# A recurrent block's eighteen-slot schedule: two PSUM rings of two banks become one of four, and steps change slots

## The diff under test

The two rings become one ring of four banks, and its items are taken in the order of the table. For the number of items to divide by four and a bank to hold one item, two steps are split: `h` now fills two banks with one half each (the halves for the first four mixes and for the fifth), emptied one by one, and `ut` fills a bank for each sequence. The matmuls and the elementwise instructions stay the same except that the copy of `ut` becomes two. Five groups of entries in the table move: `ut` from slot 6 to slot 2; `gn_mean` behind `n1` and `g0x` in slot 3; `gate` from slot 7 to slot 8, behind `a1`; `td` from slot 11 to slot 8 and `w` from 12 to 11; `k0` from slot 8 to slots 9 and 10, cut in two halves, with `k1` from slots 9 and 10 to 11 and 12. Of the rings, every use of `P_`, `pP`, `F_`, `pF` becomes `R_`, `pR`; these replacements are left out below.

```diff
     SLOTS_OF = [
         [("e", "fv0"), ("l", "v0x"), ("p", "x2")],
         [("e", "fv1"), ("l", "v0y"), ("l", "u"), ("p", "stats")],
-        [("l", "v1"), ("p", "whiten")],
-        [("f", "gn_mean"), ("p", "n1"), ("l", "g0x")],
+        [("l", "v1"), ("l", "ut"), ("p", "whiten")],
+        [("p", "n1"), ("l", "g0x"), ("f", "gn_mean")],
         [("p", "shift"), ("l", "g0y"), ("f", "gn_var"), ("l", "g1x")],
         [("l", "g1y"), ("p", "h"), ("f", "gn_div")],
-        [("l", "ut"), ("p", "a0")],
-        [("f", "gate"), ("p", "a1")],
-        [("p", "k0")],
-        [("f", "o0"), ("p", "k1x")],
-        [("f", "o1"), ("p", "k1y")],
-        [("p", "td"), ("f", "stats")],
-        [("p", "w"), ("f", "whiten"), ("p", "b0")],
+        [("p", "a0")],
+        [("p", "a1")],
+        [("f", "gate"), ("p", "td")],
+        [("f", "o0"), ("p", "k0x")],
+        [("f", "o1"), ("p", "k0y")],
+        [("p", "w"), ("f", "stats"), ("p", "k1x")],
+        [("p", "k1y"), ("f", "whiten"), ("p", "b0")],
         [("f", "n2"), ("p", "b1"), ("p", "m4")],
         [("f", "shift"), ("p", "r0")],
         [("p", "r1"), ("f", "fk0")],
...
-        if name in ("h", "td", "u", "ut"):
+        if name in ("td", "u"):
             return [((name, 0), who)]
-        if name in ("n1", "w", "m4", "gn", "n2"):
+        if name in ("n1", "h", "ut", "w", "m4", "gn", "n2"):
             return [((name, h), who) for h in range(2)]
...
-    p_items, f_items = ([item for kind, step in table if kind in kinds for item in fills(kind, step)] for kinds in ("pl", "fe"))
+    items = [item for kind, step in table for item in fills(kind, step)]
...
-        pP, pF = (ctx.enter_context(nc.psum_tensor("b_p" + n, [P, 2, 512], F32)) for n in "PF")
+        pR = ctx.enter_context(nc.psum_tensor("b_pR", [P, RING, 512], F32))
...
-        P_, F_, S_ = ring_of("p", p_items), ring_of("f", f_items), ring_of("s", s_items, banks=1)
+        R_, S_ = ring_of("r", items, banks=RING), ring_of("s", s_items, banks=1)
...
                 elif s == "h":
                     pe.wait_ge(loaded_k.sem, loaded_k.seen)
                     pe.wait_ge(*u0_ready(i, 1))
-                    bank = fill(pe, P_, pP, i, "h", 0)
                     for k, (lo, size) in enumerate(((0, 4 * DM), (4 * DM, DM))):
+                        bank = fill(pe, R_, pR, i, "h", k)
                         for c in range(KC):
-                            mm = nc.tensor.matmul(bank[0:size, k * TOK:k * TOK + TOK], w1[:, c, lo:lo + size], u0[:, c, :], start=(c == 0), stop=(c == KC - 1))
-                    mm.then_inc(*P_.filled.up())
+                            mm = nc.tensor.matmul(bank[0:size, 0:TOK], w1[:, c, lo:lo + size], u0[:, c, :], start=(c == 0), stop=(c == KC - 1))
+                        mm.then_inc(*R_.filled.up())
...
                 elif s == "ut":
-                    bank = fill(pe, P_, pP, i, "ut", 0, moved=[("u", 0)])
                     for g in range(G):
-                        mm = nc.tensor.transpose(bank[:, g * P:g * P + P], uT[:, g * T:g * T + T], ident[:, :])
-                    mm.then_inc(*P_.filled.up())
+                        bank = fill(pe, R_, pR, i, "ut", g, moved=[("u", 0)])
+                        nc.tensor.transpose(bank[:, 0:P], uT[:, g * T:g * T + T], ident[:, :]).then_inc(*R_.filled.up())
```

More of the change, by code:

```diff
@@ L856, in phase_b @@
                    z_ready, xk_ready, xr_ready, squared, x4_ready, gn_step] + ln_step + var_ready + rstd_ready + xn_ready + first_set + shifted
-        for ring in (P_, F_, S_):
+        for ring in (R_, S_):
             signals += [ring.filled] + list(ring.emptied.values())
@@ L874, in skip @@
             def skip(at, kind, step):
-                ring = P_ if kind in "pl" else F_
+                ring = R_
                 mine = [name for name, w in fills(kind, step) if who in ("pe", w)]
@@ L929, in load @@
                     wait(xn_ready[0].all(i + -1))
-                    wait(P_.full(i + -1, "w", 1))
+                    wait(R_.full(i + -1, "w", 1))
                 sp.dma_start(x1g[:, :, :], x1_v[:, bass.ds(i.times(G), G), :]).then_inc(*y_loaded.up(16))
@@ L1026, in project @@
                     pe.wait_ge(*xn_ready[0].all(i))
-                    turned(P_, pP, i, "n1", xn[0])
+                    turned(R_, pR, i, "n1", xn[0])
                 elif s == "h":
@@ L1045, in project @@
                             if m:
-                                mm.then_inc(*P_.filled.up())
+                                mm.then_inc(*R_.filled.up())
                 elif s == "m4":
                     for h in range(2):
-                        bank = fill(pe, P_, pP, i, s, h, moved=[("h", 0)])
+                        bank = fill(pe, R_, pR, i, s, h, moved=[("h", 1)])
                         for m in range(2):
@@ L1063, in project @@
                     pe.wait_ge(*xm_ready(i, 4))
-                    bank = fill(pe, P_, pP, i, "td", 0)
+                    bank = fill(pe, R_, pR, i, "td", 0)
                     for c in range(KC):
                         mm = nc.tensor.matmul(bank[0:DD, 0:TOK], td1[:, c, :], xm[1][:, c, :], start=(c == 0), stop=(c == KC - 1))
-                    mm.then_inc(*P_.filled.up())
+                    mm.then_inc(*R_.filled.up())
                 elif s == "w":
                     for h in range(2):
-                        bank = fill(pe, P_, pP, i, "w", h, moved=[("td", 0)])
+                        bank = fill(pe, R_, pR, i, "w", h, moved=[("td", 0)])
                         for m in range(2):
@@ L1073, in project @@
                             mm = nc.tensor.matmul(bank[:, m * TOK:m * TOK + TOK], td2[:, at:at + P], th, start=True, stop=True)
-                        mm.then_inc(*P_.filled.up())
+                        mm.then_inc(*R_.filled.up())
                 elif s == "u":
-                    bank = fill(pe, P_, pP, i, "u", 0)
+                    bank = fill(pe, R_, pR, i, "u", 0)
                     pe.wait_ge(*ruk_ready(i, 1))
@@ L1094, in scan @@
                         pe.wait_ge(*r_split(i, g + 1))
[L1095 removed]
+                        pe.wait_ge(*R_.out(i, "k", 1))
                     else:
@@ L1108, in scan @@
                     if g == 0:
-                        pe.wait_ge(*P_.out(i, "v", 1))
+                        pe.wait_ge(*R_.out(i, "v", 1))
                     for c in range(KC):
@@ L1172, in project @@
                 elif s == "n1":
-                    affine_norm(P_, pP, i, 0, xm_ready)
+                    affine_norm(R_, pR, i, 0, xm_ready)
                 elif s == "h":
-                    bank = take(act, P_, pP, i, "h", 0)
                     for k, tile in enumerate((hid[:, :], hid4)):
-                        ins = nc.scalar.activation(tile, bank[0:tile.shape[0], k * TOK:k * TOK + TOK], ACT.Tanh)
-                    ins.then_inc(*P_.emptied["act"].up())
+                        bank = take(act, R_, pR, i, "h", k)
+                        nc.scalar.activation(tile, bank[0:tile.shape[0], 0:TOK], ACT.Tanh).then_inc(*R_.emptied["act"].up())
                 elif s[0] in "kr":
                     h = int(s[1])
-                    bank = take(act, P_, pP, i, s[0], h)
+                    bank = take(act, R_, pR, i, s[0], h)
                     if h == 0 and s[0] == "k" and (i + -2).exists():
@@ L1187, in project @@
                     nc.scalar.activation(dst[:, 2 * h:2 * h + 2, :], bank.rearrange("p (m n) -> p m n", m=2), ACT.Copy)\
-                        .then_inc(*P_.emptied["act"].up())
+                        .then_inc(*R_.emptied["act"].up())
                 elif s == "td":
-                    bank = take(act, P_, pP, i, "td", 0)
-                    nc.scalar.activation(th, bank[0:DD, 0:TOK], ACT.Tanh).then_inc(*P_.emptied["act"].up())
+                    bank = take(act, R_, pR, i, "td", 0)
+                    nc.scalar.activation(th, bank[0:DD, 0:TOK], ACT.Tanh).then_inc(*R_.emptied["act"].up())
                 elif s == "w":
                     for h in range(2):
-                        bank = take(act, P_, pP, i, "w", h)
+                        bank = take(act, R_, pR, i, "w", h)
                         for m in range(2):
@@ L1197, in project @@
                             ins = nc.scalar.activation(wT[par][:, c, :], bank[:, m * TOK:m * TOK + TOK], ACT.Exp, bias=col("L2_xattn_time_decay", c))
-                        ins.then_inc(*P_.emptied["act"].up())
-                    act.wait_ge(*P_.out(i, "w", 1))
+                        ins.then_inc(*R_.emptied["act"].up())
+                    act.wait_ge(*R_.out(i, "w", 1))
                     for h in range(2):
@@ L1203, in project @@
                     g = int(s[1])
-                    bank = take(act, P_, pP, i, "v", g)
+                    bank = take(act, R_, pR, i, "v", g)
                     if g == 0 and (i + -2).exists():
@@ L1207, in project @@
                     nc.scalar.activation(v_pad[par][:, g, :, :].rearrange("p n (z j) -> p n z j", j=HD)[:, :, 0:3:2, :],
```

(56 more changed lines are left out.)

41 lines of the change are left out of this document (20 added, 21 removed).

## The computation

```python
xa = _ln(x, ln1_w, ln1_b)
sx = concatenate([state[:, 1:2] - xa[:, :1], xa[:, :-1] - xa[:, 1:]], axis=1)
xxx = tanh((xa + sx * maa_x) @ maa_w1).reshape(b, l, 5, DM)           # DM = 32
xxx = einsum('blfd,fde->blfe', xxx, maa_w2)
xk, xw, xv, xr, xg = split(xa[:, :, None] + sx[:, :, None] * (maa_stack + xxx))
w = exp(-exp(time_decay + tanh(xw @ td_w1) @ td_w2))                  # per head, 32 heads of 16
r, k, v, g = xr @ Wr.T, xk @ Wk.T, xv @ Wv.T, silu(xg @ Wg.T)
def step(s, rkvw):                                                     # over the 128 tokens
    a = k_t[..., :, None] * v_t[..., None, :]
    out = einsum('bhi,bhij->bhj', r_t, u * a + s)
    return a + w_t[..., :, None] * s, out
og = group_norm(out) * gn_w + gn_b
x1 = x + (og * g) @ Wo.T
xc = _ln(x1, ln2_w, ln2_b)
xk2, xr2 = xc + sx2 * ffn_maa_k, xc + sx2 * ffn_maa_r
return x1 + sigmoid(xr2 @ Wfr.T) * (square(relu(xk2 @ Wfk.T)) @ Wfv.T)
```

## The kernel as it stood

| | |
|---|---|
| median of 3 runs | 4952.09 us (4950.98 to 4964.63) |
| the profiled execution | 4954.79 us, its span 4953.1 us |
| granted TensorE clock, mean of the span | 0.931 |
| busy, of the span | PE 86%, PE weight load 53%, DVE 45%, ACT 32%, POOL 28% |
| the recurrent block | about 1125 to 3130 us of the span; PE busy 1691.74 us in it, granted clock 0.91 |
| one turn in its steady part (2000 to 2120 us) | PE busy 105.66 us, DVE 71.20, ACT 39.92, POOL 49.10 |

### Its profile

The page is one execution under the profiler, slowest core; times in us unless marked ns, Lnnn a source line. Parts: engine busy times, 40 slices in busy tenths (PEclk is TensorE's granted clock), DMA queues, the critical chain, the costliest instruction groups (busy, mean ns, idle before and its releaser), DMA issues. The chain is left out here.

```text
span 4953.1 us, 76449 instructions
## 1 busy us (share of the span) xinstructions
PE 4257.4 (86%) x29408; PEld 2619.6 (53%) x29408; DVE 2205.2 (45%) x2561; ACT 1588.5 (32%) x3441; POOL 1388.4 (28%) x1124
## 2 busy tenths in 40 slices
PE   7999999966788888888888886688979898988989
PEld 5666666634556666666565664444444444444444
DVE  4655566634566665555566654313040313223130
ACT  2545554542233333333333332222131313132131
POOL 2333333323444444333444431111020201011010
PEclk8999999987899999999999998899989898999999
DMA  2111111102000000000000000300000000000000
GB/s 91 60 62 62 59 55 63 54 29 102 19 29 26 23 23 23 23 23 23 23 23 25 23 18 12 140 3 24 6 20 25 1 26 0 26 0 26 4 13 8
DMA packets 102181, 160.17 MB, mean 32 GB/s; under 512 B 16848, under 2 KB 34384, under 8 KB 101424
## 3 DMA queue, kind: packets, MB, share of 16 engines
q1 hardware_dynamic: 101936, 156.42, 9.4%
HBM read 106.03 MB, written 41.94 MB: 30 GB/s over the span
## 5 line engine op out<-in xcount | busy, mean ns | idle before, releaser
L1377 DVE COPY_PREDICATED b_A<-b_mask,b_pS 128x2048 f32<-128x2048 uint32 x128 | 456.7, 3568 | 266.7 <-PE b_pS L1103 265.7
L1685 PE MATMUL c_pR<-c_xT,c_fc_w 128*128 128x512 f32 x1024 | 454.2, 606 | 7.4 <-ACT c_xT L1758 7.4
L1749 PE MATMUL c_pR<-c_proj_w,c_wide 128*128 128x512 f32 x1024 | 441.6, 593 | 6.2 <-ACT c_wide L1758 6.2
L1880 DVE TENSOR_TENSOR c_x<-c_x,c_pR 128x512 f32<-128x512 f32 x32 | 22.0, 688 | 913.8 <-PE c_pR L1749 913.8
L695 POOL TENSOR_TENSOR a_S<-a_S,a_negmax 128x2048 f32<-128x2048 f32 x64 | 231.1, 3610 | 563.2 <-DVE a_negmax L629 563.2
L1530 POOL TENSOR_TENSOR b_R<-b_R,b_Wh 128x512 f32<-128x512 f32 x192 | 220.3, 1147 | 497.3 <-PE b_pS L1103 497.3
L1103 PE MATMUL b_pS<-b_R,b_kT 32*128 32x128 f32 x7168 | 296.3, 296 | 57.9 <-DVE b_A L1377 28.6
L1892 POOL TENSOR_TENSOR c_rstd<-c_veps,c_half 128x1 f32<-128x1 f32 x64 | 41.0, 640 | 1055.3 <-DVE c_veps L1807 1055.3
L1685 PEld LDWEIGHTS c_pR<-c_xT,c_fc_w 128*128 128x128 f32 x1024 | 198.8, 195 | 259.1 <-issue 248.8
L1103 PEld LDWEIGHTS b_pS<-b_R,b_kT 32*128 32x128 f32 x7168 | 251.1, 195 | 154.3 <-issue 61.1
L1749 PEld LDWEIGHTS c_pR<-c_proj_w,c_wide 128*128 128x128 f32 x1024 | 193.9, 190 | 253.9 <-issue 241.1
(11 more groups left out here) (236 smaller groups left out, 8192.8 us busy)
## 6 DMA issues: line engine op xcount, KB each, us to landing
a_c<-ctx SPq DMA_DIRECT2D x16, 512.0 KB, 3.7
a_x<-x SPq DMA_DIRECT2D x16, 512.0 KB, 4.5
a_kexp<-a_kT SPq DMA_DIRECT2D x512, 16.0 KB, 1.8
a_xl<-x SPq DMA_DIRECT2D x32, 256.0 KB, 2.7
a_cl<-ctx SPq DMA_DIRECT2D x32, 256.0 KB, 3.0
mid_x<-a_xl SPq DMA_DIRECT2D x32, 256.0 KB, 3.0
mid_wy<-a_wy SPq DMA_DIRECT2D x32, 256.0 KB, 2.1
b_x1g<-mid_x SPq DMA_DIRECT2D x16, 512.0 KB, 4.1
```

The costliest lines, as they stand in the source:

```text
L1377: nc.vector.copy_predicated(A[:, :, :].rearrange("p q (n two h) -> p q n two h", two=2, h=h)[:, :, :, 1, :], masks[h][:, :].bitcast(U32).r ...
L1685: mm = nc.tensor.matmul(bank, w[:, c, m * P:m * P + P], src[:, c, :], start=(c == 0), stop=(c == KC - 1))
L1749: mm = nc.tensor.matmul(bank, fcT[:, m, g * T:g * T + T], proj_w[:, m, :], start=(m == 0), stop=(m == FC - 1))
```

## A guess before measuring

TensorE, busiest but idle some 14 us of each 120 us turn, was the bound; gains of 7.1, 0.4, 0.5 and 1 us made 9 us in some 14 to 15 turns, 125 us: 4827 us, range 4785 to 4895.

## On the chip

Run time went down by 3.2%.

| | us, median | ratio to before |
|---|---|---|
| before | 4955.04 (4950.98 to 4964.63) | 1 |
| after | 4799.24 (4798.30 to 4800.08) | 0.9684 (0.9672 to 0.9696) |

The changed kernel is 3.2% faster, 156 us. The forecast was 4827 us in a range of 4785 to 4895 us. The profiled execution took 4800.08 us, its span 4798.4 us, at a mean granted clock of 0.942 (0.931 before).

The account below looks back on a forecast made before the run.

Parts of the forecast that it names:

- The first term: At g0, TensorE's 6.0 us wait for n1's bank and 1.9 us of halved clock go, 0.8 back: 7.1 us a turn.
- The second term: At a0, the 1.7 us wait for ut goes, but the product then meets POOL's join: 0.4 us counted.
- The third term: The 3.9 us wait for POOL's add of the mixes, 2.9 us slow clock behind, mostly stays: 0.5 us gained.
- The fourth term: Behind the third wait, w's wait and short ring waits of b0, m4 go; r0 meets POOL's adds: 1 us.
- The way in which the time could have ended on the other side: td's low-clock wait and scores squeezed into slots 12 to 14 cost about 9 us against 7: 4980 us; slower 0.05.

## Afterwards

### Why the prediction was right, and where a term was mis-sized

**The main cause** of the 156 us is the order of the steps and not the number of banks: the new table of steps alone, on the old rings, gave 147 us. The largest part is the order in which ScalarE meets its work in slot 3. In the kernel before it came first to the square of the group norm (`gn_mean`), whose input VectorE delivers late, and could not empty the transposes of n1 that already stood in their bank. TensorE stood still for 6.0 us of each turn in front of g0 (the first half of the projection that makes g), and the first eight matmuls of it took 3.78 us and not 1.99. With nothing but the square's entry moved behind n1 and g0x the kernel took 4852.1 us against 4953.5 (ratio 0.9798, 0.9782 to 0.9814): 101 of the 156 us. With all of the change but this entry it took 4853.9 us, 55 us more than with it. The two numbers differ since four banks also take part of that wait away: with them the wait moved to the next scores and was 2.95 us there.

**The first term** was that this wait goes, with the slow clock behind it, 7.9 us, and 0.8 us come back at the next scores: 7.1 us a turn. Together with the 0.4 us for ut, 7.5 us. From the scores of slot 2 to the product of slot 7 a turn went from 32.82 to 25.49 us, 7.3 us less, and the wait at the scores was 0.98 us. So this was right in size. The reason given was mixed: it named both the four banks and the square behind n1, without saying which is needed. The order is. With the table alone, on two rings of two banks, the kernel took 4806.6 us; with the ring of four alone, 4887.3 us; with both, 4799.2 us. On top of the table the ring is worth some 7 us, about 0.15%, and the ratios' intervals (0.9687 to 0.9719 with the table alone, 0.9672 to 0.9696 with both) overlap.

**The second term** said that the 1.7 us wait for ut goes, but that TensorE then comes to the product too early for GpSimd's join, with 0.4 us a turn left. The mechanism is right. TensorE stands for 1.90 us ahead of the product, and though the profile names ScalarE's copy of the scores, that copy had ended 0.8 us before the product began (2079.38 and 2080.19), and GpSimd's join 0.1 us before it (2080.09). With ut put back alone the kernel took 4801.6 us, so the move is worth nothing that can be measured, less than the 0.4 us a turn that was forecast.

**The third term failed in size.** The wait for GpSimd's adds of the mixes was to stay but for 0.5 us a turn, since td (the decay projection, now first) needs four adds where k0 (the first half of the key projection) needed three. From the product of slot 7 to the scores of slot 9 a turn lost 4.1 us, 1.8 of which are matmuls that moved elsewhere: 2.4 us a turn are gained. With the entries of slots 7 to 12 put back the kernel took 4839.0 us, 40 us more than with them. The forecast saw that a1 (the second half of the mixes that k0 and td read) no longer stands behind gate on VectorE, but took that for cheap. In the kernel before:

```profile
2049.31 0.69 DVE L1424 SCALAR_TENSOR_TENSOR b_z<-b_z,b_gT 128x512 f32<-128x512 f32 x1 [3.24 <-ACT b_z L1267]
...
2050.83 1.65 DVE L1354 SCALAR_TENSOR_TENSOR b_xm<-b_pP,b_vec,b_sx 128x256 f32<-128x256 f32 x4
```

In the traces VectorE starts a1's mixes 7.4 us after the product before (2043.44 to 2050.83) and 4.1 us after it in the changed kernel (2080.19 to 2084.30), as it does not wait for ScalarE's gate; GpSimd's pair of adds starts 8.3 and 5.6 us after it. That 2.7 us pays for the fourth add (1.4 us, half of the pair's 2.76) and leaves 1.1 to 1.3: k0 started 9.6 us after the product, td starts 8.5 us after it. The rest is clock: before, sixteen matmuls took 6.59 us against 3.72 at full clock, 2.9 us lost; in the changed kernel td lost 1.6 us. How the 40 us divide between gate's place and the exchange of td and k0 is open, as no run parted them.

**The fourth term** was 1 us behind slot 9: short waits of w, of b0 and of m4 go, and r0 then meets GpSimd's adds. It measured 0.8 us, but not by its parts. The short waits of b0 (0.93 us) and of the scores ahead of w (0.74 us) went. The one at m4 did not, and there the forecast was wrong: it was 0.96 us for VectorE and is 1.56 us for ScalarE, because in one common ring m4 takes the bank that n2 held. And r0, which was to wait for GpSimd, goes on at once in the turns shown, as the wait at m4 comes ahead of it.

**The sum**: 9 us a turn were forecast, and 10.5 us measured on one turn (120.02 to 109.54): the third term gave 1.9 us more, the others together 0.4 less. The forecast counted its 9 us for about 14 turns, 125 us. In the mean of the 14 full turns 10.1 us were gained (119.5 to 109.4), 142 of the 156 us; the other 14 lie in the first turn and at the ends of the block, for which the forecast had no term. The way in which the time could have ended on the other side, td waiting longest at a low clock, did happen in kind (a wait of 2.99 us, 3.55 us for 1.94) but was cheaper than the wait it replaced.

**Banks or order.** The gap of 6.0 us came in 15 of 16 turns, and its wait was for a bank, but the engine that owed the bank had itself idled 5.50 us for something else. More banks alone gave 66 us, the order alone 147 us. The Trainium skill, on its page "Perfetto Trace Analysis", section Optimization Strategy, says of such a gap, repeating on the engine that should be saturated, that it can mean too little PSUM; the runs agree in part (66 us), and the measured order of causes decides. **The clock.** Eight matmuls took 3.78 us for 1.99 behind the 6.02 us wait, sixteen 6.59 us for 3.72 behind the 3.93 us wait: 1.9 and 1.8 times as long, as most of them ran at the lower of the engine's two levels, 1.2 GHz and not 2.4 (granted clock 0.50 and 0.55 in these stretches, 1.00 in the sixteen matmuls at 2028.85 us). The Trainium skill, "TensorE: Matmul & The Clock Gate", section HAM oscillation, says that waits between bursts of matmuls send the clock back to half; the trace agrees. Long waits are not needed for it: with only the square moved, no wait in the 27 us ahead of the product was longer than 1.73 us, and its 64 small matmuls still took 3.49 us for 1.96 (granted clock 0.54).

### What to carry to other kernels

When TensorE waits for a bank, look first at what the engine that empties it was doing in the meantime. If it idled itself, at the head of its own order, for a step that nobody needs soon (5.50 us ahead of the square here), moving that step behind the emptying can be worth more than more banks (101 us against 66 here), which only let TensorE walk on to the next thing that this engine owes it (2.88 us at the scores with four banks alone). And price a wait with the clock behind it: in these traces 1.6 to 2.9 us of slow matmuls followed waits of 3 to 6 us. The estimates of two experiments that left out such a loss were too low by 22 and 32 us. When a step needs several engines, compare the ends of all of them with its start: the profile named ScalarE for the wait at the product, and GpSimd had ended it.

### What the runs showed of the hardware that was not expected

Small instructions of VectorE on operands in SBUF stretch until what GpSimd does beside them ends. In the kernel before, on 128x64 elements:

```profile
2040.40 0.23 DVE L1411 TENSOR_TENSOR b_z<-b_grstd 128x64 f32<-128x64 f32 x1
2040.66 1.01 DVE L1413 TENSOR_TENSOR b_z<-b_z,b_gsum 128x64 f32<-128x64 f32 x1
2041.71 1.28 DVE L1415 TENSOR_SCALAR b_z<-b_z 128x64 f32<-128x64 f32 x1
...
2040.54 1.05 POOL L1530 TENSOR_TENSOR b_R<-b_R,b_Wh 128x512 f32<-128x512 f32 x1 [5.04 <-PE b_pS L1103]
2041.67 1.26 POOL L1537 TENSOR_TENSOR b_R<-b_R 128x512 f32<-128x512 f32 x1
```

The third and fourth step of the group norm's division end where GpSimd's multiplication and addition end. In the changed kernel with only the square put back ahead of n1, GpSimd's multiplication starts behind them:

```profile
2104.76 0.23 DVE L1411 TENSOR_TENSOR b_z<-b_z,b_gsum 128x64 f32<-128x64 f32 x1
2105.02 0.20 DVE L1413 TENSOR_SCALAR b_z<-b_z 128x64 f32<-128x64 f32 x1
...
2105.40 1.05 POOL L1528 TENSOR_TENSOR b_R<-b_R,b_Wh 128x512 f32<-128x512 f32 x1 [5.72 <-PE b_pS L1102]
2105.50 2.02 DVE L1417 TENSOR_TENSOR b_o<-b_o,b_grstd 128x1024 f32<-128x1024 f32 x1
2106.52 2.13 POOL L1535 TENSOR_TENSOR b_R<-b_R 128x512 f32<-128x512 f32 x1
```

The same two take 0.23 and 0.20 us. Here the last step of VectorE takes 2.02 us for 1.22, and GpSimd's join behind it 2.13 for 1.26, so that the stretching goes both ways. The product starts 0.1 us after the join, at 2108.75, so in this turn the 0.9 us are paid by TensorE. In the kernel before, the two stretched steps made VectorE 1.9 us longer, of which a0's mixes could have gained at most some 0.9 us: they start at 2044.42, and the matmuls that they need end at 2043.50. The Trainium skill, "SBUF — State Buffer", section SBUF: two separate sides, says that GpSimd and VectorE (with two inputs in SBUF, or in a mode that uses both of its ports) take a shared pair of ports as a lock for a whole instruction, and the one that comes second is blocked. These rows agree with it. No run took this cost away alone, so what it is worth in time is open.
